# A graph layer with a two-expert feed-forward part: the router's mean as one-column matmuls on x, with the second LayerNorm's statistics shared between two engines

## What was changed

The sum over nodes of (x - mean) * r, where r is one over the root, is taken as the sum of x * r minus the sum of mean * r. TensorE takes each tile of `X` itself as weights (two halves of 128 features) and the tile's r as a moving column of one; a last matmul with ones adds the sum of `nmr` = -mean * r. The result stands in two columns, so the turning falls away and VectorE copies it. Two of every seven tiles get their mean and their sum of squares on ScalarE, the other five by `bn_stats`; roots are taken after 28, 42 and 49 tiles. ScalarE normalises tiles 0 to 17 between its sums, VectorE tiles 18 to 48 after the routing. The indices are published before the last softmax; SyncE loads the first expert's W1, ScalarE's queue the second's. ScalarE runs a one-element Exp and a one-element Gelu ahead of the first real ones.

```diff
-XH = 4 * XP
-XD = NT - 10
+XG = [4 * XP, 6 * XP, NT]
+XA = 2
+XD = 18
...
+        nmr = zs[:].rearrange("p j a -> p (j a)")[:, 0:NT]
...
-            sp.wait_ge(x2_ready, 1)
+            sp.wait_ge(x1_made, 1)
+            sp.wait_ge(hotT_ready, NB + 1)
             sp.dma_start(gb[:, 0, :], gamma.unsqueeze(0).to_broadcast([P, C])).then_inc(e_loaded, 16)
             sp.dma_start(gb[:, 1, :], beta.unsqueeze(0).to_broadcast([P, C])).then_inc(e_loaded, 16)
-            sp.wait_ge(route_ready, 1)
-            which = [sp.value_load(route_i[0:1, e:e + 1], min_val=0, max_val=NE - 1) for e in range(TOP)]
-            for e, n in enumerate(which):
-                sp.dma_start(w1_sb[:, e], W1[bass.ds(n, 1)].rearrange("o (k p) f -> p (o k) f", p=P)).then_inc(w1_loaded, 16)
-                sp.dma_start(b1_sb[:, e, :], b1[bass.ds(n, 1)].rearrange("o (f p) -> p (o f)", p=P),
-                             allow_slow_non_contiguous=True).then_inc(w1_loaded, 16)
+            sp.wait_ge(chosen, 1)
+            which = [sp.value_load(route_i[0:1, 0:1], min_val=0, max_val=NE - 1)]
+            sp.dma_start(w1_sb[:, 0], W1[bass.ds(which[0], 1)].rearrange("o (k p) f -> p (o k) f", p=P)).then_inc(w1_loaded, 16)
+            sp.dma_start(b1_sb[:, 0, :], b1[bass.ds(which[0], 1)].rearrange("o (f p) -> p (o f)", p=P),
+                         allow_slow_non_contiguous=True).then_inc(w1_loaded, 16)
+            which.append(sp.value_load(route_i[0:1, 1:2], min_val=0, max_val=NE - 1))
...
+            pool.wait_ge(x2_ready, 2 * FG)
+            stage(0, 0, FG)
+            stage(1, 1, FG)
             pool.wait_ge(x2_ready, XD)
             pool.wait_ge(x2_late, NT - XD)
-            stage(0, 0, FG)
-            stage(1, 1, FG)
...
-            for n, (a, e, e_act) in enumerate(((0, XH, XH), (XH, NT, XD))):
-                root(len(LN) + n, rstd[:, a:e])
-                act.wait_ge(x2_scaled, n + 1)
-                for t in range(a, e_act):
-                    nc.scalar.activation(acc_tile(t)[:, 0:C], X[:, t, :], ACT.Identity, bias=sc[:, 3, t:t + 1],
+            def sums(c):
+
+                act.wait_ge(x1_made, c + 1)
+                for t in range((c + 1) * XP - XA, (c + 1) * XP):
+                    nc.scalar.activation(acc_tile(t)[:, 0:C], X[:, t, :], ACT.Identity, scale=-1.0 / C,
+                                         accum_out=sc[:, 3, t:t + 1]).then_inc(x1_summed, 1)
+                    act.wait_ge(x1_summed, 2 * ((c + 1) * XA - (c + 1) * XP + t) + 1)
+                    nc.scalar.activation(acc_tile(t)[:, 0:C], X[:, t, :], ACT.Square, bias=sc[:, 3, t:t + 1],
+                                         accum_out=sc[:, 2, t:t + 1]).then_inc(x1_summed, 1)
+
+            def normal(a, e):
+
+                for t in range(a, e):
+                    nc.scalar.activation(acc_tile(t)[:, 0:C], X[:, t, :], ACT.Identity, bias=nmr[:, t:t + 1],
                                          scale=rstd[:, t:t + 1]).then_inc(x2_ready, 1)
-            act.wait_ge(mean_made, 1)
-            nc.scalar.copy(sq[0:1, :], bank[0][0:1, 0:C]).then_inc(mean_kept, 1)
-            act.wait_ge(mean_made, 2)
-            nc.scalar.copy(mcol[:], bank[1][:, 16:16 + KC]).then_inc(mean_kept, 1)
+
+            x2_root = len(LN)
+            for c in range(4):
+                sums(c)
+            root(x2_root, rstd[:, 0:XG[0]])
+            sums(4)
+            act.wait_ge(x2_scaled, 1)
+            normal(0, 6)
+            sums(5)
+            root(x2_root + 1, rstd[:, XG[0]:XG[1]])
+            normal(6, 12)
+            sums(6)
+            root(x2_root + 2, rstd[:, XG[1]:XG[2]])
+
+            nc.scalar.activation(small[0:1, 30:31], small[0:1, 31:32], ACT.Exp)
+            normal(12, XD)
             act.wait_ge(soft_in, 1)
             nc.scalar.activation(route[:, 2, :], route[:, 1, :], ACT.Exp).then_inc(soft_out, 1)
             act.wait_ge(soft_in, 2)
             nc.scalar.activation(route[:, 6, :], route[:, 5, :], ACT.Exp).then_inc(soft_out, 1)
             act.wait_ge(soft_in, 3)
             nc.scalar.activation(route[:, 12, 0:1], route[:, 11, 0:1], ACT.Exp).then_inc(soft_out, 1)
+            act.wait_ge(chosen, 1)
+            second = act.value_load(route_i[0:1, 1:2], min_val=0, max_val=NE - 1)
+            act.dma_start(w1_sb[:, 1], W1[bass.ds(second, 1)].rearrange("o (k p) f -> p (o k) f", p=P)).then_inc(w1_loaded, 16)
+            act.dma_start(b1_sb[:, 1, :], b1[bass.ds(second, 1)].rearrange("o (f p) -> p (o f)", p=P),
+                          allow_slow_non_contiguous=True).then_inc(w1_loaded, 16)
+            nc.scalar.activation(small[0:1, 30:31], small[0:1, 31:32], ACT.Gelu)
...
-            by_act, by_dve = list(range(XH, XD)), list(range(XD, NT))
-            order = list(range(XH))
-            for k in range(max(len(by_act), len(by_dve))):
-                order += by_act[k:k + 1] + by_dve[k:k + 1]
-            for k, t in enumerate(order):
+            for t in range(NT):
                 n = LAST if t == NT - 1 else P
-                if t < XD:
-                    pe.wait_ge(x2_ready, t + 1)
-                else:
-                    pe.wait_ge(x2_late, t - XD + 1)
-                ins = mm(bank[0][0:1, 0:C], ones[0:n, 0:1], acc_tile(t)[0:n, 0:C], start=(k == 0), stop=(k == NT - 1))
-            ins.then_inc(mean_made, 1)
-            pe.wait_ge(mean_kept, 1)
-            for k in range(KC):
-                ins = mm(bank[1][:, 16 + k:17 + k], sq[0:1, k * P:(k + 1) * P], ones[0:1, 0:1], start=True, stop=True)
+                if t == 0 or t in XG:
+                    pe.wait_ge(x2_scaled, 1 + (XG.index(t) + 1 if t else 0))
+                for k, o_ in enumerate((0, 2)):
+                    mm(bank[o_][:, 0:1], X[0:n, t, k * P:(k + 1) * P], rstd[0:n, t:t + 1], start=(t == 0), stop=False,
+                       skip_group_check=True)
+            pe.wait_ge(rm_summed, 1)
+            for k, o_ in enumerate((0, 2)):
+                ins = mm(bank[o_][:, 0:1], ones[:], small[:, 29:30], start=False, stop=True, skip_group_check=True)
...
+            def x2_stats(g):
+
+                a, e = ([0] + XG)[g], XG[g]
+                dve.wait_ge(x1_summed, 2 * XA * (e // XP))
+                st, s_ = stat[:, a:e, :], [sc[:, k, a:e] for k in range(3)]
+                lo = stat[:, a:e, :].rearrange("p (c t) s -> p c t s", t=XP)
+                v.tensor_tensor(sc[:, 1, a:e], st[:, :, 2], st[:, :, 5], ALU.add).then_inc(dve_own, 1)
+                v.tensor_tensor(nq[:, a:e], st[:, :, 1], st[:, :, 4], ALU.add).then_inc(dve_own, 1)
+                own.n += 2
+                own(v.tensor_tensor(sc[:, 0, a:e], st[:, :, 1], st[:, :, 4], ALU.subtract))
+                own(v.scalar_tensor_tensor(out=sc[:, 0, a:e], in0=sc[:, 0, a:e], scalar=C / 4.0, in1=sc[:, 0, a:e],
+                                           op0=ALU.mult, op1=ALU.mult))
+                v.tensor_scalar(mean[:, a:e], nq[:, a:e], 0.5, None, ALU.mult).then_inc(dve_own, 1)
+                own.n += 1
+                own(v.tensor_tensor(sc[:, 1, a:e], sc[:, 1, a:e], sc[:, 0, a:e], ALU.add))
+
+                def by_act(x):
+                    return x.rearrange("p (c t) -> p c t", t=XP)[:, :, XP - XA:XP]
+                v.tensor_copy(by_act(sc[:, 1, a:e]), by_act(sc[:, 2, a:e])).then_inc(dve_own, 1)
+                own.n += 1
+                own(v.tensor_scalar(by_act(mean[:, a:e]), by_act(sc[:, 3, a:e]), -1.0, None, ALU.mult))
+                v.tensor_scalar(rstd[:, a:e], sc[:, 1, a:e], 1.0 / C, LN_EPS, ALU.mult, ALU.add).then_inc(var_ready, 1)
+                ln_root(own, len(LN) + g, rstd[:, a:e])
+                own(v.scalar_tensor_tensor(out=nmr[:, a:e], in0=mean[:, a:e], scalar=-1.0, in1=rstd[:, a:e],
+                                           op0=ALU.mult, op1=ALU.mult))
+                dve.sem_inc(x2_scaled, 1)
+
             for c in range(NXP + 2):
 
                 if c < NXP:
@@ -1404,18 +1461,16 @@
                     v.tensor_tensor(xc, xc, a3[:, (c - 1) * XP:c * XP, 0:C], ALU.add).then_inc(x1_made, 1)
                 if c > 1:
                     dve.wait_ge(x1_made, c - 1)
-                    for t in range((c - 2) * XP, (c - 1) * XP):
+                    for t in range((c - 2) * XP, (c - 1) * XP - XA):
                         ins = v.bn_stats(stat[:, t, :], X[:, t, :])
                     own(ins)
-                for n, (a, e) in enumerate(((0, XH), (XH, NT))):
-                    if e == (c - 1) * XP:
-                        ln_stats(own, len(LN) + n, stat[:, a:e, :], [sc[:, k, a:e] for k in range(4)], mean[:, a:e], rstd[:, a:e])
-                        own(v.scalar_tensor_tensor(out=sc[:, 3, a:e], in0=mean[:, a:e], scalar=-1.0, in1=rstd[:, a:e],
-                                                   op0=ALU.mult, op1=ALU.mult))
-                        dve.sem_inc(x2_scaled, 1)
-            for t in range(XD, NT):
-                v.tensor_scalar(acc_tile(t)[:, 0:C], X[:, t, :], mean[:, t:t + 1], rstd[:, t:t + 1],
```

(25 more changed lines are left out.)

## The computation

```python
xn = _layernorm(x)
x = x + gnn(xn, edge_index, ...) + mix(xn, ...)
x2 = _layernorm(x)                       # (x - mean) / sqrt(var + 1e-5), over 256 features
# the feed-forward part, on x2
logits = mean(x2, axis=nodes) @ Wr + br  # 8 numbers
routing_weights = softmax(logits)
...
routing_weights = softmax(routing_weights * scale)
top_w, top_i = top_k(routing_weights, 2) ; top_w = softmax(top_w)
h = gelu(x2 @ W1[e] + b1[e])             # for the two chosen e: 256 -> 512
y = h @ W2[e] + b2[e]                    # 512 -> 256
x = x + _layernorm_gamma_beta(sum_e top_w[e] * y_e + x2)
```

## Where the time went without the edit

| | before |
|---|---|
| time, median of 3 (lowest to highest) | 2720.31 us (2720.06 to 2721.6) |
| the profiled execution's own time | 2723.87 us |
| its span | 2722.1 us |
| busy PE / DVE / ACT / POOL | 2080.9 / 1730.2 / 882.8 / 1656.8 us |
| mean granted TensorE clock | 0.84 |
| VectorE starts on the seven groups | 2269.05 us |
| first matmul of the experts | 2344.7 us |

### Profiler output for the unedited kernel

One profiled execution on the slowest core, in us unless ns is written; L12 is line 12 of the kernel. 1 busy time (PEld: TensorE's weight loads), 2 busy tenths in 40 slices (PEclk: granted clock), 3 DMA queues, 4 the chain that ended last, 5 costly groups with the idle time before them and its releaser, 6 DMA issues.

```text
span 2722.1 us, 37147 instructions
## 1 busy us (share of the span) xinstructions
PE 2080.9 (76%) x8328; PEld 1419.6 (52%) x8329; DVE 1730.2 (64%) x3616; ACT 882.8 (32%) x1863; POOL 1656.8 (61%) x1763
## 2 busy tenths in 40 slices
PE   6677777777777777777777778887888673799997
PEld 4545455454445454545444455555555441477776
DVE  5666666666666666666666677777777668243344
ACT  3533333333333333233333332222222222333332
POOL 3377777777777777777777777777777770000000
PEclk9778878878887878788878788888888776899999
DMA  8755555555555555555555555555555550100000
GB/s 266 236 144 151 144 145 152 149 143 148 149 149 145 149 148 148 144 149 152 144 145 152 149 148 156 162 162 163 154 163 162 136 135 14 32 18 17 17 17 25
DMA packets 182607, 359.22 MB, mean 132 GB/s; under 512 B 39571, under 2 KB 92651, under 8 KB 182572
## 3 DMA queue, kind: packets, MB, share of 16 engines
q0 software_dynamic: 82848, 233.35, 32.9%
q1 hardware_dynamic: 98052, 123.87, 15.0%
q10 hardware_dynamic: 1672, 1.59, 0.2%
HBM read 325.91 MB, written 32.75 MB: 132 GB/s over the span
## 4 chain that ended last, share of the span: by engine, by line
PE 37%; issue 16%; DVE 15%; DMA 12%; ACT 11%; POOL 7%; DVEq 1%; POOLq 0%; ACTq 0%; SPq 0%
DMA work<-h_tab,idx 11%; PE bank L903 9%; POOL work L582 7%; PE bank L1016 6%; ACT work L682 4%; PE bank L1006 4%; DVE zs L1297 4%; PE bank L921 3%; PE bank L912 3%; DVE acc L1327 2%; PE bank L815 2%; DVE zb L1298 2%; DVE zb L1299 2%; DVE zb L1300 1%; PE bank L910 1%
## 5 line engine op out<-in xcount | busy, mean ns | idle before, releaser
L582 POOL DMA_INDIRECT work<-h_tab,idx x1712 | 1620.6, 947 | 521.9 <-issue 451.2
L903 PE MATMUL bank<-work 128*128 128x264 f32 x3424 | 1077.6, 466 | 300.3 <-DVE acc L1327 291.0
L903 PEld LDWEIGHTS bank<-work 128*128 128x128 f32 x3424 | 732.0, 228 | 556.0 <-DVE acc L1327 392.0
L1319 DVE TENSOR_TENSOR work<-work,bank 128x1024 f32<-128x1024 f32 x428 | 520.3, 1216 | 167.8 <-issue 146.4
L1327 DVE TENSOR_TENSOR acc<-bank,acc 128x264 f32 x854 | 366.0, 429 | 285.1 <-PE bank L903 280.7
L690 ACT ACTIVATE bank<-zb 128x64 f32<-128x64 f32 x214 | 48.7, 228 | 1453.2 <-DVE zb L1302 1453.2
L1212 DVE TENSOR_TENSOR work<-bank,cols 128x1024 f32<-128x1024 f32 x215 | 261.1, 1215 | 0.0
L684 ACT ACTIVATE work<-work,ones 128x1024 bf16<-128x1024 bf16 x215 | 246.8, 1148 | 7.0
L682 ACT ACTIVATE work<-work,pcol 128x1024 bf16<-128x1024 bf16 x215 | 243.5, 1132 | 9.3 <-DMA work<-dst_d 9.3
L609 POOL COPY work<-acc 128x768 f32 (+2 forms) x17 | 13.6, 803 | 369.7 <-PE bank L968 297.3
L1297 DVE TENSOR_REDUCE zs<-bank 128x128 f32<-128x384 f32 x214 | 118.1, 552 | 156.9 <-DMA work<-h_tab,idx 155.2
(11 more groups left out here) (236 smaller groups left out, 1882.6 us busy)
## 6 DMA issues: line engine op xcount, KB each, us to landing
work<-dst_d SPq DMA_DIRECT2D x216, 256.0 KB, 3.9
work<-h_tab,idx POOLq DMA_INDIRECT x1712
xx_d<-acc SPq DMA_DIRECT2D x49, 256.0 KB, 3.0
xnt_c<-xx_d SPq DMA_DIRECT2D x66, 128.0 KB, 3.8
h_tab<-acc SPq DMA_DIRECT2D x49, 132.0 KB, 3.1
xn_c<-xx_d SPq DMA_DIRECT2D x49, 128.0 KB, 2.2
q2t_d<-q2t_c SPq DMA_DIRECT2D x49, 128.0 KB, 1.8
out<-wqkv SPq DMA_DIRECT2D x16, 384.0 KB, 2.5
```

Of the source, the lines that this page charges most:

```text
L582: nc.gpsimd.indirect_dma_start(out=ring[q][:, j, :], out_offset=None, in_=h_tab, in_offset=bass.IndirectOffsetOnAxis(ap=idx[:, q, j:j + 1] ...
L903: ins = mm(bank[MB[(q * SB + s) % len(MB)]][:, 0:TW], hot[q][:, s * G + g, :], ring[q][:, s * G + g, :], start=(g == 0), stop=(g == G - 1))
L1319: v.tensor_tensor(m, m, ex, ALU.mult).then_inc(msg_ready, 1)
```

## On the chip

Run time stayed within half a per cent, up by 0.41%.

| | before | after |
|---|---|---|
| time, median of 8 runs each, side by side | 2722.21 us | 2732.95 us (2731.28 to 2735.14) |
| ratio to before, 95% interval | | 1.0041 (1.003 to 1.0052) |
| span of the profiled execution | 2722.1 us | 2731.4 us |
| first record of the node sum | 2302.78 us | 2298.88 us |
| end of the node sum | 2327.15 us | 2341.72 us |

A forecast was written before the change was run, and what follows sets the result against it. Statistics, node sum, router and W1 loading follow one another where the change acts; the rest is TensorE-bound from 2344.7 us. The terms, +17 - 3 = +14 us, gave a forecast of 2733 us, range 2712 to 2739.

The forecast's parts named there:

- The low clock: Node sum: begins at clock 0.50, one-column matmuls not shown to lift it; the 98 then take about 44 us.
- Sum begins and ends: Node sum on TensorE: begun at 2300, ends near 2344 at the low clock, 17 us later than 2327.
- The shared statistics: VectorE's bn_stats: groups of seven tiles shrink to five, saving 0.66 us a group, 4.6 us in all.
- The last roots: After ScalarE's six normalised tiles and two tiles of sums (about 1.4 us each): near 2320 us, not 2317.
- Behind the sum: Router and W1 loads after the node sum: savings together take 3 to 4 us off the path.
- the hidden table load: Router, behind the node sum: the table load of 1.28 us is hidden, part of the 3 to 4 us.
- publishing earlier: Router: the choice of experts is published 0.9 us earlier, part of the 3 to 4 us.
- The sum of the terms: Whole kernel: +17 us from the node sum, -3 us behind it, +14 us in all.
- the slower outcome: Whole kernel: slower by over 0.2%, chance 0.48.
- The forecast's other branch: Node sum at full clock: 22.5 us in all, begun at 2300, ends near 2326, 1 us earlier than before.
- The other side: Clock rises as before, sum ends at 2326, router savings stand: about 2716 us; faster by over 0.2% given 0.28.

## Review

### Why the prediction was right, and where its terms were off

**Main cause.** The sum over nodes as 98 one-column matmuls ran at a granted clock of 0.50 from first to last, 42 us for 196 records. With x as the moving operand and all else as changed, the clock rose to 1.00 about 3 us into the sum, which then took 23.3 us, and the kernel took 2715.79 us instead of 2732.95. With eight matmuls of 512 columns ahead of the sum, which bring the clock to 1.00, the same one-column records started every 0.112 us at 1.00 and every 0.213 us after the fall to 0.50. So the cause is measured from both sides: the form decides whether the clock rises, and the clock decides the price of the load. A 128-column load does not by itself keep the clock down: the wide matmuls ahead of the sum load 128 columns too, with 512 moving, and the clock went from 0.50 to 1.00 under them (0.63 on average from 2290 to 2294 us, 1.00 from then on). Forms between 1 and 256 moving columns were not tried.

**The low clock.** The prediction held it a little likelier that one-column matmuls would leave the clock low. It took 0.115 us a record at full clock from a short one-column run, 22.5 us in all, and about 44 us at the low clock (twice 22.5 is 45). A record took 0.214 us (41.97/196), so the sum took 42.8 us with its last matmuls. The Trainium skill, in "TensorE: Matmul & The Clock Gate", section "What's actually happening", says that the default clock is the low one and that activity of the engine releases it. The trace agrees for 256-column matmuls (0.50 to 1.00 about 3 us into the sum); it also shows an engine busy for 42 us that stays at 0.50, so a busy row in a profile is not by itself what releases it. The same page, section "LDWEIGHTS (loading the stationary operand)", gives a load's time as its columns divided by 1.2, in ns, which makes an estimate of 107 ns for 128 columns. The spacing of the records here was 112 ns at 1.00 and 213 ns at 0.50, and the load records themselves last longer, as successive ones overlap (186 ns the shortest, 333 ns at 0.50); the measurements decide.

**Sum begins and ends.** The forecast was a start near 2300, an end near 2344 and 17 us lost. It started at 2298.88 and ended at 2341.72, against 2327.15 before: 14.6 us lost. Of the 2.4 us between forecast and measurement, about half are the earlier start and half the shorter sum. Before the change the start had to wait for ScalarE's first normalised tile at 2302.78; it now comes 3.9 us sooner. But 0.95 us of that was there before the changed part began, since VectorE reached the seven groups at 2268.10 in this execution, against 2269.05.

**The shared statistics.** Five bn_stats instead of seven a group were to save 0.66 us a group, and did (1.65 us against 2.31). The four groups ahead of the first roots gave 2.6 us to the start of the sum; only this part is on the path, so the 4.6 us that were counted for all seven groups are not a gain in time. The last roots were forecast near 2320, with ScalarE's two tiles of sums at 1.4 us each; they cost 1.05 us each (starts at 2274.03 and 2275.08), which explains 0.7 us, and the last factors stood at 2317.1, about where they stood before. For the other 2 us the forecast gives no source. TensorE never waited for them: its piece has no gap, nor has it in the kernel with x moving.

**Behind the sum.** Three to 4 us were forecast and 3.3 us came. From the end of the sum to the first expert matmul it took 17.55 us before (2344.70 - 2327.15) and 14.21 us after (2355.93 - 2341.72). It came in three parts of about 1 us. One is the copy and turning that fell away: end of the sum to the first softmax operation went from 1.58 to 0.59 us. From there to the published choice it went from 6.97 to 5.76 us. The forecast named the hidden table load of 1.28 us and 0.9 us from publishing earlier for this stretch; but most of that load had run beside VectorE's first softmax operations, and from these to the first exponential it went from 0.97 us (2328.73 to 2329.70) to 0.68 (2342.31 to 2342.99), 0.29 us less. Another 0.63 us is a VectorE operation that ran beside a GpSimd copy before the change (last section), which the forecast did not have. The third is the loads: from the choice to the first expert matmul it went from 9.0 to 7.86 us. Asking on two queues was not all gain: the last b1 was issued 2.07 us after the choice instead of 4.08, but took 5.75 us to land where it had taken 4.87.

**The sum of the terms.** +14.6 - 3.3 is +11.2 us at the first expert matmul, where +14 was forecast. The spans differ by 9.3 us and the medians by 10.7. Behind that matmul the profiled execution after the change was 1.9 us quicker, 1.46 of it near the end, where the execution before had a dip of the granted clock to 0.75 (mean of 4 us) while its last full group began (that group's down matmuls, those with W2, took 11.32 us, after the change 10.38). The change does nothing there, and the dip is in that execution alone: in the profiles of the changed kernel and of its three variants the same pause has 1.00. So it belongs to that one execution, and not to the change.

**How much of the hit was luck.** The direction and the mechanism came out as forecast; the slower outcome had been given 0.48. That 2733 met 2732.95 is partly luck: the forecast added about 13 us to the 2720.31 us measured before it, while the kernel before now took 2722.21 us and the change added 10.7. The forecast's other branch does not add up as written either: 22.5 us from a start at 2300 end at 2322.5, not at 2326, and it names nothing for the 3.5 us between.

**The other side.** The strongest way to a gain was that the clock rises as before, the sum ends at 2326 and the time is 2716 us. The clock never rose under one-column matmuls, but the kernel with x moving is that case reached by another road: 2715.79 us, 5.9 us below before. In its trace the sum ends 5.1 us sooner than before (2322.04 against 2327.15) and the routing and loads take 2.1 us less (15.49 against 17.55), 7.2 us together at the first expert matmul. But 1.0 us of it was there before the changed part began (VectorE reached its groups at 2268.02, against 2269.05), and the medians show 5.9.

### What to carry to other kernels

Count a reduction on TensorE by what is loaded and what moves, at both clocks: a form with equal work at full clock (98 x 2 x 0.112 = 22 us against 98 x 0.22 = 21.6 us) cost 42 us, because it never brought the clock up. After a pause of TensorE, where this kernel's clock stood at 0.50, let the big operand move and the one column be the weights, even if the result then has to be turned (about 1 us here); and read the granted clock of the stretch, not the busy share, which was 100% all along. Do not count on filler matmuls: eight of 512 columns ahead of the stretch brought its end 3.75 us forward, and sixteen more inside it made the kernel 25 us slower (2756.18 against 2730.95).

### What the runs showed of the hardware that was not expected

- In the kernel with a 512-column filler matmul after every third tile of the sum, the fillers took 1.92 of every 4.27 us at the low clock, and the granted clock still fell to 0.50, about 4 us after the sum began, and stayed there for the 60 us to its end.
- A one-row operation of VectorE was probably held up by GpSimd. Before the change `tensor_scalar` on eight numbers took 0.79 us while GpSimd's copy of a staged group ran; the same operation after the change, with the staging long done, took 0.16 us. Timeline of before, then of after (start us, us, engine, line, operation):

```profile
2330.51 0.83 POOL L609 COPY work<-acc 128x768 f32 x1 [6.07 <-PE bank L968]
2330.57 0.79 DVE L1434 TENSOR_SCALAR route<-route 1x8 f32<-1x8 f32 x1
```

```profile
2343.85 0.16 DVE L1489 TENSOR_SCALAR route<-route 1x8 f32<-1x8 f32 x1
```

The operation ends when the copy ends (2331.36 and 2331.34), and half of the 1.2 us that the choice gained is this. Not every operation is slowed so: in the changed kernel five bn_stats beside another such copy took 1.73 us, as the groups without one did. The Trainium skill, in "SBUF — State Buffer", section "Who interferes with whom", describes a port pair that VectorE and GpSimd lock for a whole instruction, `tensor_scalar` in a two-port mode among the takers; the two ends agree with it, though no run here took the copy away alone.
